# Window attention with its keys one quarter ahead, and dense attention with paired maxima and single key scores

**Profile.** The page is one execution under the profiler, slowest core; times in us unless marked ns, Lnnn a source line. Parts: engine busy times, 40 slices in busy tenths (PEclk is TensorE's granted clock), DMA queues, the critical chain, the costliest instruction groups (busy, mean ns, idle before and its releaser), DMA issues. The chain is left out here.

```text
span 3568.7 us, 66606 instructions
## 1 busy us (share of the span) xinstructions
PE 2787.4 (78%) x16367; PEld 1144.4 (32%) x16367; DVE 2327.4 (65%) x5084; ACT 2118.3 (59%) x4614; POOL 1163.7 (33%) x2710
## 2 busy tenths in 40 slices
PE   6887887899653885887877787887778748888877
PEld 4665565676520111111111111111111321222234
DVE  3545445333655787878787787778776448777746
ACT  2534442333458886888878888887883235566620
POOL 0000000000017665667766766666674000000000
PEclk8888889999865555557556656555565678999988
DMA  2000000000541000001001000100100051111000
GB/s 58 2 2 2 2 2 1 25 0 1 162 138 28 24 24 23 21 24 29 21 22 29 25 23 24 29 22 22 29 21 13 1 182 32 33 37 33 28 8 24
DMA packets 130919, 109.43 MB, mean 31 GB/s; under 512 B 14952, under 2 KB 129928, under 8 KB 130512
## 3 DMA queue, kind: packets, MB, share of 16 engines
q1 hardware_dynamic: 130512, 105.37, 10.0%
HBM read 61.67 MB, written 42.47 MB: 29 GB/s over the span
## 5 line engine op out<-in xcount | busy, mean ns | idle before, releaser
L1413 ACT ACTIVATE se_junk<-se_score,se_nt 128x512 bf16<-128x512 f32 x1024 | 725.2, 711 | 79.0 <-POOL se_nt L1174 49.5
L1158 POOL TENSOR_TENSOR se_work<-se_side,se_score 128x512 f32<-128x512 bf16 x512 | 586.3, 1163 | 174.3 <-DVE se_ext L1471 162.5
L1549 DVE TENSOR_SCALAR se_drop<-se_g_p 128x512 bf16<-128x512 f32 x512 | 352.2, 688 | 207.6 <-PE se_g_p L1354 194.7
L1433 ACT ACTIVATE se_w<-se_h_p 128x512 f32<-128x512 f32 x512 | 300.8, 588 | 298.9 <-PE se_h_p L1364 298.6
L1464 DVE TENSOR_SCALAR_CACHE_REDUCE se_score<-se_cb 128x512 f32<-128x512 f32 x512 | 347.2, 681 | 131.8 <-PE se_cb L1332 116.2
L1354 PE MATMUL se_g_p<-se_stack_q,se_stack_k 54*128 54x512 bf16 x512 | 284.5, 556 | 181.6 <-DVE se_drop L1549 176.1
L1865 DVE TENSOR_REDUCE dn_stat<-dn_s_p 128x1 f32<-128x512 f32 x512 | 323.9, 684 | 102.9 <-PE dn_s_p L1806 99.9
L1417 ACT ACTIVATE se_side<-se_score,se_level 128x512 bf16<-128x512 f32 x512 | 362.3, 712 | 3.5 <-POOL se_level L1180 2.9
L1471 DVE MAX8 se_ext<-se_work 128x8 f32<-128x512 f32 x512 | 344.6, 685 | 0.0
L1363 PE MATMUL se_h_p<-se_drop,se_neg_i 128*128 128x512 bf16 x512 | 287.6, 562 | 58.7 <-ACT se_w L1433 56.9
L1844 ACT ACTIVATE dn_e<-dn_h_p 128x1024 f32<-128x1024 f32 x256 | 251.6, 1022 | 137.2 <-PE dn_h_p L1797 133.5
(11 more groups left out here) (342 smaller groups left out, 4848.8 us busy)
## 6 DMA issues: line engine op xcount, KB each, us to landing
se_stack_k<-parts SPq DMA_DIRECT2D x128, 96.0 KB, 2.7
parts<-ps_part SPq DMA_DIRECT2D x24, 384.0 KB, 3.7
parts<-ps_part SPq DMA_DIRECT2D x24, 256.0 KB, 2.4
se_score_q<-parts SPq DMA_DIRECT2D x64, 96.0 KB, 2.3
se_score_k<-parts SPq DMA_DIRECT2D x64, 96.0 KB, 2.4
se_stack_q<-parts SPq DMA_DIRECT2D x64, 96.0 KB, 2.6
parts<-pd_part SPq DMA_DIRECT2D x16, 384.0 KB, 3.2
dn_stack_q<-parts SPq DMA_DIRECT2D x64, 96.0 KB, 2.3
```

Of the source, the lines that this page charges most:

```text
L1158: pool.tensor_tensor(work[:, j % 8, :], side[:, j, :], score[:, (r - back) % 2, j, :], ALU.mult).then_inc(s_wk, 1)
L1413: act.activation(junk[:, n % 2, :], score[:, p, col, :], ACT.Sign, bias=nt[:, p, col:col + 1], accum_out=cs[:, p, rnd, col:col + 1]).then_ ...
L1433: act.activation(w[:, ch % 2, i, :], h_p[:, :], ACT.Exp).then_inc(s_exp, 1)
L1549: dve.tensor_scalar(drop[:, ch % 2, i, :], g_p[:, :], 0.0, None, ALU.is_lt).then_inc(s_mk, 1)
```

**Starting point.**

- measured, median of 3: 3572.12 us
- the profiled execution: time, span: 3570.49 us, 3568.7 us
- busy over the span: PE 78%, DVE 65%, ACT 59%, POOL 33%
- window attention, 216 to 272 us: PE 52.22 us busy of 56, DVE 24.65, ACT 25.05, granted clock 0.83
- window attention, 328 to 384 us: PE 46.13 us busy of 56, DVE 31.95, ACT 27.44, granted clock 0.88
- dense attention, 3060 to 3120 us: PE 52.28 us busy of 60, DVE 43.81, ACT 35.46, granted clock 0.93
- a maximum of 16 rows of 48 (768 numbers) on DVE, L525: 953 ns
- a 128x1024 reciprocal, and each of two 128x512 key products after it (L556, L559): 6544 ns, 748 ns

**Reference program.**

```python
# layer 0: window attention, 16 heads of 64, 4 key/value heads, window 16
q = (x @ wq.T).reshape(B, L, 16, 64)
k = (x @ wk.T).reshape(B, L, 4, 64)
v = (x @ wv.T).reshape(B, L, 4, 64)
q = q * rsqrt(mean(q * q, -1) + EPS) * q_norm_w      # per head and token
k = k * rsqrt(mean(k * k, -1) + EPS) * k_norm_w
attn = softmax(einsum('bqhd,bkhd->bhqk', q, k) * scale + bias)   # bias: -inf outside the window
out = einsum('bhqk,bkhd->bqhd', attn, v) @ wo.T
...
# layer 1, last part: dense attention, 16 heads of 8, beside a mixture of experts
attn = softmax(einsum('bqhd,bkhd->bhqk', q, k) / sqrt(8))
attn_out = einsum('bhqk,bkhd->bqhd', attn, v)
```

**Change tried.** In `window_attention`, the two reciprocal and product steps that make `kT` move from slot 3 to the end of slot 2. The mean of squared queries is made by eight accumulating matmuls 512 columns wide with a picking matrix as weights, instead of 32 matmuls with 2 columns each; its result has heads in rows and is turned by four transposes in slot 3 (the new use RT). ScalarE takes the root of 128x512 instead of 128x64, and copies the turned 128x64. The uses are 18 instead of 17, and three quarters of the values move behind RT. GpSimd builds the picking matrix once.

In `dense_attention`, `s_p` gets four banks (two pairs) and `h_p` two (two single tiles). A slot makes the maxima of an even and an odd head in one reduction of 2x512, and each key score tile has its own exponential of 512. The order on TensorE in a slot is one key score, the pair for the maxima, the other key score, then the values.

```diff
@@ -296,6 +296,8 @@
         qstd = sb("qstd", [P, TB, 2, PAIRS])
+        qstd_h = sb("qstd_h", [P, S])
+        pick = sb("pick", [P, PAIRS, P])
         qrstd = sb("qrstd", [P, 2, TB, 2, PAIRS])
@@ -315,9 +317,10 @@
 
-        Q0, K0, M0, RQ, V0 = 0, PAIRS, PAIRS + 2, PAIRS + 4, PAIRS + 5
-        USES = PAIRS + 9
-        PIECES = (((0, 1, 2), (3, 4)), ((5, 6, 7), (K0, K0 + 1)), ((M0, M0 + 1), (RQ, V0)), ((V0 + 1, V0 + 2), (V0 + 3,)))
+        Q0, K0, M0, RQ, V0, RT = 0, PAIRS, PAIRS + 2, PAIRS + 4, PAIRS + 5, PAIRS + 6
+        USES = PAIRS + 10
+        PIECES = (((0, 1, 2), (3, 4)), ((5, 6, 7), (K0, K0 + 1)), ((M0, M0 + 1), (RQ, V0)), ((RT, RT + 1, RT + 2), (RT + 3,)))
+        quarter = lambda n: 0 if n == V0 else n - RT
         wv = m.wkvT[:, 2 * P:].rearrange("p (a par d) -> p par a d", par=2, d=HD0)
@@ -351,6 +354,11 @@
                 pool.memset(pr[:, :, :, :, :], 0.0).then_inc(s_zero, 1)
+                pool.memset(pick[:, :, :], 0.0).then_inc(s_zero, 1)
+                pool.wait_ge(s_const, 32)
+                pool.wait_ge(s_zero, 4)
+                for g in range(PAIRS):
+                    pool.tensor_copy(pick[:, g, g:HEADS:PAIRS], half[:, P:P + 2]).then_inc(s_zero, 1)
 
@@ -363,12 +371,12 @@
                 pe.wait_ge(s_const, 32)
-                pe.wait_ge(s_zero, 3)
+                pe.wait_ge(s_zero, 4 + PAIRS)
 
                 def project(b, j, n):
 
                     wait(pe, s_free, USES * b + n - 1)
-                    o = bank[:, (n + j) % 2, :]
+                    o = bank[:, n % 2, :]
                     if n < K0:
@@ -377,13 +385,15 @@
                     elif n == RQ:
-                        o = o[:, 0:TB * HEADS].rearrange("p (t par g) -> p t par g", t=TB, par=2)
+                        for g in range(PAIRS):
+                            mm = pe.matmul(o, pick[:, g, :], qsq[:, g, :],
+                                           start=(g == 0), stop=(g == PAIRS - 1))
+                    elif n == RT:
                         for t in range(TB):
-                            for g in range(PAIRS):
-                                mm = pe.matmul(o[:, t, :, g], qsq[:, g, t * P:(t + 1) * P], half[:, P:P + 2], start=True, stop=True)
+                            mm = pe.transpose(o[:, t * P:(t + 1) * P], qstd_h[:, t * P:(t + 1) * P], m.ident[:, :])
                     else:
                         for w in range(4):
-                            at = (4 * (n - V0) + w) * SUB
+                            at = (4 * quarter(n) + w) * SUB
                             for par in range(2):
@@ -471,10 +481,12 @@
                     elif n == RQ:
-                        ins = act.activation(qstd[:, :, :, :].rearrange("p t a g -> p (t a g)"), o[:, 0:TB * HEADS], ACT.Sqrt,
-                                             bias=m.eps[:, 1:2])
+                        ins = act.activation(qstd_h[:, :], o, ACT.Sqrt, bias=m.eps[:, 1:2])
+                    elif n == RT:
+                        ins = act.activation(qstd[:, :, :, :].rearrange("p t a g -> p t (a g)"),
+                                             o.rearrange("p (t n) -> p t n", t=TB)[:, :, 0:HEADS], ACT.Copy)
                     else:
-                        g = n - V0
+                        g = quarter(n)
                         ins = act.activation(vw[:, j, 4 * g:4 * g + 4, :].rearrange("p a b -> p (a b)"), o, ACT.Copy)
@@ -549,9 +561,8 @@
                         normalise(TB * b + t - 1, (t - 1) % TB)
-                    if t == 3 and projects(b):
-
-                        nb, nj = b + 1, 1 - j
+                    nb, nj = b + 1, 1 - j
+                    if t == 2 and projects(b):
                         wait(dve, s_free, USES * nb + M0 + 2)
@@ -559,7 +570,8 @@
                         ins.then_inc(s_k, 1)
-                        wait(dve, s_free, USES * nb + RQ + 1)
+                    if t == 3 and projects(b):
+                        wait(dve, s_free, USES * nb + RT + 1)
                         dve.reciprocal(qrstd[:, nj, :, :, :], qstd[:, :, :, :]).then_inc(s_qr, 1)
@@ -1697,15 +1709,15 @@
         zr = sb("zr", [P, TB, QUAD, 1])
-        s_p = pb("s_p", [P, 2, S])
-        h_p = pb("h_p", [P, 2, PAIR, S])
+        s_p = pb("s_p", [P, 2, PAIR, S])
+        h_p = pb("h_p", [P, 2, S])
         u_p = pb("u_p", [P, S])
         f_p = pb("f_p", [P, S])
-        (s_load, s_ld0, s_ld1, s_vld0, s_vld1, s_st0, s_st1, s_sc, s_max0, s_max1, s_sp, s_split, s_T, s_Tc, s_hp, s_exp,
+        (s_load, s_ld0, s_ld1, s_vld0, s_vld1, s_st0, s_st1, s_sc, s_max, s_sp, s_split, s_T, s_Tc, s_hp, s_exp,
          s_pv, s_u, s_F, s_zr, s_tok, s_pass, s_init) = map(sem, (
-             "load", "ld0", "ld1", "vld0", "vld1", "st0", "st1", "sc", "max0", "max1", "sp", "split", "T", "Tc", "hp", "exp",
+             "load", "ld0", "ld1", "vld0", "vld1", "st0", "st1", "sc", "max", "sp", "split", "T", "Tc", "hp", "exp",
              "pv", "u", "F", "zr", "tok", "pass", "init"))
-        s_ld, s_vld, s_st, s_max = (s_ld0, s_ld1), (s_vld0, s_vld1), (s_st0, s_st1), (s_max0, s_max1)
+        s_ld, s_vld, s_st = (s_ld0, s_ld1), (s_vld0, s_vld1), (s_st0, s_st1)
         LD = 4 * 16
@@ -1752,8 +1764,8 @@
                     if not isinstance(g, int) or g + 1 < N:
-                        wait(sp, s_hp, SLOTS8 * (g - 2))
-                        wait(sp, s_sc, TILES * (g - 1) + 1)
+                        wait(sp, s_hp, TILES * (g - 2))
+                        wait(sp, s_sc, SLOTS8 * (g - 1) + 1)
                         sp.sem_inc(s_pass, 1)
@@ -1780,31 +1792,36 @@
                             wait(pe, s_vld[qr], 16 * (alike(r, batch, back) + 1))
-                        wait(pe, s_exp, SLOTS8 * q + 2 * ch + 2)
+                        wait(pe, s_exp, TILES * q + 4 * ch + 4)
                         for i in range(QUAD):
                             mm = pe.matmul(u_p[COL * i:COL * i + VW, :], vq[:, qr, ch, i, :], e[:, ch % 2, i, :],
                                            start=(ch == 0), stop=(ch == TB - 1))
                         mm.then_inc(s_pv, 1)
 
                     for s in range(SLOTS8):
-                        if keys(g):
+                        def key_scores(par):
+
                             q = (r - 2) % QUADS
                             ch, p = s // 2, s % 2
+                            wait(pe, s_exp, TILES * (g - 2) + 2 * s + par - 1)
+                            pe.matmul(h_p[:, par, :], stack_k[rows_of(par, STAT), q, p, ch * P:(ch + 1) * P],
+                                      stack_q[rows_of(par, STAT), q, p, :], start=True, stop=True).then_inc(s_hp, 1)
+
+                        if keys(g):
                             if s == 0:
                                 wait(pe, s_st[r % 2], 64 * (alike(r, batch, 2) + 1))
-                            wait(pe, s_exp, SLOTS8 * (g - 2) + s - 1)
-                            for par in range(2):
-                                mm = pe.matmul(h_p[:, s % 2, par, :], stack_k[rows_of(par, STAT), q, p, ch * P:(ch + 1) * P],
-                                               stack_q[rows_of(par, STAT), q, p, :], start=True, stop=True)
-                            mm.then_inc(s_hp, 1)
+                            key_scores(0)
                         if maxima(g):
                             if s == 0:
                                 wait(pe, s_ld[r % 2], LD * (alike(r, batch, 0) + 1))
-                            for n in (2 * s, 2 * s + 1):
-                                i, t = n // TB, n % TB
-                                wait(pe, s_max[n % 2], TILES // 2 * g + n // 2)
-                                pe.matmul(s_p[:, n % 2, :], stack_q[rows_of(i), r, i // 2, t * P:(t + 1) * P],
-                                          stack_k[rows_of(i), r, i // 2, :], start=True, stop=True).then_inc(s_sc, 1)
+                            pair, t = s // TB, s % TB
+                            wait(pe, s_max, SLOTS8 * g + s - 1)
+                            for par in range(2):
+                                mm = pe.matmul(s_p[:, s % 2, par, :], stack_q[rows_of(par), r, pair, t * P:(t + 1) * P],
+                                               stack_k[rows_of(par), r, pair, :], start=True, stop=True)
+                            mm.then_inc(s_sc, 1)
+                        if keys(g):
+                            key_scores(1)
                         if s == 0 and ends(g):
@@ -1839,9 +1856,10 @@
                             ch, p = s // 2, s % 2
-                            wait(act, s_hp, SLOTS8 * (g - 2) + s + 1)
                             wait(act, s_pv, TB * (g - 2) + ch - 1)
-                            act.activation(e[:, ch % 2, 2 * p:2 * p + 2, :], h_p[:, s % 2, :, :], ACT.Exp).then_inc(s_exp, 1)
+                            for par in range(2):
+                                wait(act, s_hp, TILES * (g - 2) + 2 * s + par + 1)
+                                act.activation(e[:, ch % 2, 2 * p + par, :], h_p[:, par, :], ACT.Exp).then_inc(s_exp, 1)
```

(14 more changed lines are left out.)

**Forecast.** Window attention was taken as bound by TensorE; in the dense attention VectorE's maxima took 427 us. From 3572 us, 55 less in the window stage and 50 less in the dense gave 3467 us, 8 in 10 between 3415 and 3522.

**Effect.** The kernel now needs 3.7% less time.

The kernel after takes 3436.75 us (median of 4 runs, 3431.19 to 3442.93) beside 3571.12 us before: a ratio of 0.9628, 95% interval 0.9603 to 0.9653, 134.4 us less. The profiled execution took 3432.16 us, its span 3430.4 us.

A forecast was written before the change was run, and what follows sets the result against it.

The forecast's parts named there:

- The keys' wait: Window attention: with the key step in slot 2, nearly all of TensorE's 57.1 us wait for normalised keys should go.
- The squares: Window attention: wide matmuls for the mean of squared queries save about 1.5 us for each of eight batches, 12 us.
- The clock: Window attention: with less idle time TensorE's granted clock, 0.79 to 0.90, sinks and takes back some 15 us.
- The dense attention: Dense attention: paired maxima, 312 us busy for 427, cut a slot from about 1.8 to some 1.6 us: 50 us less.
- The other side: Single key scores serialise TensorE and ScalarE, clock falls: dense grows 70 us, window gains only 45, 3597 us; slower: 0.04.

**Why the prediction was right, and where its terms were off.**

The time forecast was 3467 us, 3415 to 3522; measured were 3436.75. Both stages gained, as foreseen. The main causes: in the window attention (81.3 us gained) TensorE no longer stands before the normalised keys, 57.1 us in the kernel before, makes the squares in 19.6 us less, and keeps its clock for most of the stage; in the dense attention (51.8 us) the score tiles for the maxima have four banks instead of two, so that TensorE hardly stands any more before a bank that VectorE holds (60.5 us before, 7.2 after). Four banks without any pairs brought all but 4 us of that.

**The keys' wait (57.1 us).** The step that makes the keys was to run a quarter earlier, behind work that TensorE still has, and the wait was said to vanish. It did: no wait for `kT` is left. But the idle time ahead of the scores fell only from 60.3 to 16.9 us. New waits with no producer in the profile stand there, 5.77 and 5.31 us the longest, before the first scores of the loop's second and third pass, with two of about 1 us behind them. They stand where the wait for the keys had stood, which seems to have covered them. Behind the first of them the clock is 0.50 again (246.2 to 250.0 us), so the kernel after still loses some clock. Moving the keys alone gave 59.3 us of stage by the trace and 3514.61 us in all, against 3571.68.

**The squares (12 us).** The mean of squared queries by wide matmuls was to save 12 us, which was too small. TensorE's records for them went from 81.6 to 56.3 + 5.7 us, 19.6 less. The forecast priced the wide matmuls rightly (7.1 us a batch, measured 7.03), but took off half of the saving, 1.6 of 3.1 us a batch, for the turn and ScalarE's longer root; the turn took 0.7 us a batch, and TensorE waited for ScalarE's copy behind it 1.2 us in the whole stage.

**The clock (15 us to be given back).** This step failed, in sign. Less idle time was said to lower the granted clock; it rose, from 0.85 to 0.96 between the first score and the last. The kernel before showed why: after 8 us without work the clock was 0.50, and 128 score matmul records took 2.55 us where others took 1.54; behind 10.10 us of 2-column matmuls it was 0.50 as well, and 32 matmul records with the values took 2.90 us where others took 1.96. The four groups of matmuls outside the squares that profited (query projections, values, scores, value projections) were busy 24.2 us less (7.1 + 5.0 + 4.8 + 7.3), while the output projection took 57.1 us in both kernels. So 43.4 us of idle time ahead of the scores, 19.6 of squares and 24.2 of clock make 87.2; about 6 us of small waits that grew bring it to the 81.3 measured, where 55 were forecast. Wide squares alone (3533.02 us) lifted the clock to 0.91 and the earlier keys alone to 0.88.

The Trainium skill, in "TensorE: Matmul & The Clock Gate", section "What's actually happening", says that the gate passes all pulses or half of them according to how busy the engine has been, and that activity releases it. The stretches here agree, 1.00 and 0.50; they add that an engine whose records fill the whole stretch can fall too, if its matmuls have two columns.

**The dense attention (50 us).** The forecast was cheaper maxima in pairs and an even beside an odd head on TensorE. Measured were 51.8 us, but neither reason brought them, so that the size came out is in good part luck. A reduction in pairs took 1220 ns, as estimated, and VectorE 306.1 us for 312. Yet with each pair reduced in two steps the kernel took 3437.14 us, the same. Putting an even beside an odd head did spare TensorE 30.7 us of busy time, yet with pairs of one head the kernel took 3441.52 us, within noise. Single key scores alone made it slower, 3586.37 us. What gained was the number of banks: with single maxima, single reductions and single key scores, but four banks for the maxima instead of two, it took 3523.58 us, and its stage 419.5 us where two banks took 483.8. TensorE's weight loads for the maxima waited 11.8 us for VectorE where they had waited 99.6 with two banks and 171.8 in the kernel before, its matmuls 0.3 us for 17.0 and 60.5. The change paid for two of these banks with the key scores' double buffer.

**The other side (3597 us).** Single key scores did tie TensorE to ScalarE: TensorE now idles 53.3 us before them, waiting for ScalarE, and in the kernel before not at all (its weight loads for them: 223.1 and 73.5 us). That took the place of the 60.5 us for the maxima: over the stage TensorE is idle for 68.8 us after and was for 68.6 before. Its idle time therefore does not show the gain of 51.8 us. The other two engines' does: VectorE waited 58.5 us for score tiles where it had waited 99.9, ScalarE 79.1 for key scores where it had waited 133.5. And at full clock TensorE made 356 matmul records in 60 us (from 2916.1 us) where it had made 311 (from 3242.7 us). That the new wait costs less because less ready work stands behind it is argued, not tried by itself. The clock did not fall.

**What to carry to other kernels.**

An engine that works in order can lose at a full buffer not only the wait, but also time for the ready work that stands behind it, and the engines that need that work wait too. Where banks are scarce, try which reader gains by them (here two more for the maxima were worth far more than the two taken from the key scores), and see whether depth alone brings the gain before one pairs operations for it. When a wait of several us on TensorE goes, count the slow matmuls behind it as well, and look in the same trace for what the wait may have covered.

**What the runs showed of the hardware that was not expected.**

TensorE's granted clock was 0.68 in the mean of 10.10 us in which it counted as busy throughout, with 64 matmul records of two columns and a weight load each, and was 0.50 behind them; with wide matmuls for the same sums it stayed at 1.00. Busy time of TensorE is no measure of its work either: over the dense attention the same number of matmuls (2299 and 2298 records) was 400.24 us busy before and 348.06 us after, at the same granted clock of 0.95, since matmuls in a row overlap: a single one shows as 0.39 us, and two in a row start 0.22 us apart.

At the loop's edge TensorE stood up to 5.77 us before its first scores with nothing in the profile to wait for. Whether it was fetching its code there was not tried.
